# Another order of work between attention and the experts

## What was changed

The list behind attention is put in another order. The last Wo tiles, their layernorms and both routings come before most of the shared expert; the silu and the multiplication of the first two units of quarter 2 are taken out of their place (LATE) and put behind. Quarter 2 of the shared expert is finished, with its down products, before the experts; of quarter 3 only the first unit is, and its other three units and four down products go into experts 0 and 1. Statistics of the last four layernorms are taken by VectorE (bn_stats) instead of ScalarE. The identity expert's part of tiles 8 to 15 is worked out as a scale and shift of x1 from kept statistics, so the eight loads of layernorm rows for it fall away. GpSimd clears the gather tiles and reads the table back. The fourth set of weight buffers is dropped, experts 1, 4, ... and 2, 5, ... change sets, and the addition of expert 0's rows comes behind the last shared down product.

```diff
-NW = 4
-BUF = [0, 1, 2, 0, 1, 2, 0, 1, 2, 0, 1, 2, 0, 1, 3]
+NW = 3
+BUF = [(0, 2, 1)[e % 3] for e in range(NE)]
-WO_LAST = {1: [(0, 0), (0, 1)], 2: [(1, 0)], 3: [(1, 1)], 4: [(2, 0), (2, 1)], 5: [(3, 0)], 6: [(3, 1)]}
+WO_LAST = {1: [(0, 0), (0, 1)], 2: [(1, 0), (1, 1)], 3: [(2, 0), (2, 1)], 4: [(3, 0), (3, 1)]}
-LN2_LAST = {3: 0, 5: 1, 6: 2, 7: 3}
+LN2_LAST = {3: 0, 4: 1, 5: 2, 6: 3}
+LATE = ((("S", 2), 0), (("S", 2), 1))
@@ stages
-    out = [("T2", 11), ("lg", 2), ("g", s(2, 0)), ("wo", 12), ("rk", 2), ("u", s(2, 0)),
-           ("wo", 13), ("ln2", 12), ("g", s(2, 1)), ("ln2", 13), ("T2", 12), ("u", s(2, 1)),
-           ("wo", 14), ("T2", 13), ("ln2", 14), ("g", s(2, 2)), ("wo", 15), ("u", s(2, 2)),
-           ("ln2", 15), ("T2", 14), ("g", s(2, 3)), ("T2", 15), ("u", s(2, 3)), ("lg", 3),
-           ("g", s(3, 0)), ("rk", 3), ("u", s(3, 0)), ("sd", 8), ("g", s(3, 1)), ("sd", 9), ("u", s(3, 1)),
-           ("g", s(3, 2)), ("sd", 10), ("u", s(3, 2)), ("sd", 11), ("g", s(3, 3)), ("idx", 0), ("u", s(3, 3)),
-           ("T", 0)]
+    out = [("g", s(2, 0)), ("u", s(2, 0)), ("wo", 12), ("wo", 13), ("lg", 2), ("ln2", 12), ("g", s(2, 1)),
+           ("wo", 14), ("ln2", 13), ("T2", 12), ("wo", 15), ("ln2", 14), ("T2", 13), ("rk", 2), ("ln2", 15),
+           ("T2", 14), ("u", s(2, 1)), ("T2", 15), ("si", s(2, 0)), ("lg", 3), ("h", s(2, 0)), ("rk", 3),
+           ("si", s(2, 1)), ("h", s(2, 1)), ("g", s(2, 2)), ("u", s(2, 2)), ("g", s(2, 3)), ("u", s(2, 3)),
+           ("sd", 8), ("sd", 9), ("sd", 10), ("sd", 11), ("g", s(3, 0)), ("u", s(3, 0)), ("idx", 0), ("T", 0)]
     for e in range(NE):
...
-            if e == 0:
-                out.append(("sd", 12 + ic))
...
+        if e == 0:
+            out += [("g", s(3, 1)), ("u", s(3, 1))]
+        if e == 1:
+            for ic in (2, 3):
+                out += [("g", s(3, ic)), ("u", s(3, ic))]
+            out += [("sd", g) for g in range(12, 16)]
@@ shared_out, tiles 8 to 15
-                    DV(v.tensor_tensor(x1t(g)[:], x1t(g)[:], down, OP.add), f"sp{g}")
-                    v.wait_ge(s_l2r[m % 2], 16 * (m // 2 + 1))
-                    settle()
-                    DV(v.scalar_tensor_tensor(x1t(g)[:], l2r[m % 2][:], w15[:, g:g + 1], x1t(g)[:], OP.mult, OP.add),
-                       f"so{g}")
+                    DV(v.tensor_scalar(st2h[i][:, 0:1], st2h[i][:, 4:5], w15[:, g:g + 1], 1.0, OP.mult, OP.add))
+                    DV(v.tensor_scalar(st2h[i][:, 1:2], st2h[i][:, 5:6], w15[:, g:g + 1], None, OP.mult))
+                    settle()
+                    DV(v.tensor_scalar(x1t(g)[:], x1t(g)[:], st2h[i][:, 0:1], st2h[i][:, 1:2], OP.mult, OP.add))
+                    settle()
+                    v.wait_ge(s_pe, MS(f"t:sd{g}"))
+                    DV(v.tensor_tensor(x1t(g)[:], x1t(g)[:], down, OP.add), f"sp{g}")
@@ vector, new
+            def stats2(g):
+                settle()
+                for h in range(2):
+                    DV(v.bn_stats(bns[g % 2][:, h, :], x1t(g)[:, 512 * h:512 * (h + 1)]))
+                settle()
+                DV(v.bn_aggr(st2h[g - 8][:, 6:8], bns[g % 2][:].rearrange("p a b -> p (a b)")), f"st2_{g}")
@@ gpsimd
-            expert_w(2, 0)
+            expert_w(1, 0)
+            g_.wait_ge(s_pe, MS("t:T1_15"))
+            PL(g_.memset(xgz[0][:], 0.0), "xz0")
+            x1_low(g_)
+            g_.wait_ge(s_sc, MS("s:ln2n7"))
+            PL(g_.memset(xgz[1][:], 0.0), "xz1")
             for what, a in plan:
                 if what == "rk":
                     table(a)
+                    if a == S_LAST:
+                        g_.wait_ge(s_tb, 16 * 2 * NT)
+                        g_.wait_ge(s_pe, MS("t:wo15_1"))
+                        g_.dma_start(tabS[:].rearrange("p a c -> p (a c)"),
+                                     tab_d[0:NTAB, :].rearrange("(p a) c -> p (a c)", p=128)).then_inc(s_tab, 16)
+                elif what == "T2" and a == 15:
+                    expert_w(1, 1)
+                    expert_w(1, 2)
...
-                elif what == "sd" and a in (9, 11, 13):
-                    expert_w(1, (a - 9) // 2)
+                elif what == "sd" and a == 13:
+                    expert_w(2, 2)
+                elif what == "sd" and a == 15:
+                    rows_add(0)
                 elif what == "idx":
                     rows_in(0)
                     rows_in(1)
+                    expert_w(2, 0)
                     expert_w(2, 1)
-                    expert_w(2, 2)
                 elif what == "T":
+                    if a == 1:
+                        expert_w(3, 0)
+                        expert_w(3, 1)
                     if a + 2 < NE:
                         rows_in(a + 2)
+                elif what == "dn" and a == 0:
+                    expert_w(3, 2)
                 elif what == "dn":
                     rows_add(a)
```

More of the change, by code:

```diff
@@ L148, in build_one @@
     x1r = [x1r0, x1r1, x1r2]
-    par, _ = place("par_sb", [128, 40], F32)
+    par, o_par = place("par_sb", [128, 40], F32)
     cst, _ = place("cst_sb", [128, 80], F32)
@@ L159, in build_one @@
     st2 = [place(f"st2_{i}", [128, 8], F32)[0] for i in range(2)]
+    st2h = [place(f"st2h{i}", [128, 8], F32, None if i < 4 else o_par + 32 * (i - 4))[0] for i in range(8)]
     bns = [place(f"bns{i}", [128, 2, 6], F32)[0] for i in range(2)]
@@ L183, in build_one @@
     w_off = [[o_m1, o_m1 + 8192, o_m1 + 16384], [o_m0, o_m0 + 8192, o_m0 + 16384],
-             [o_a + 40960, o_b, o_b + 8192], [o_a, o_a + 8192, o_a + 16384]]
+             [o_a + 40960, o_b, o_b + 8192]]
     wt = [[place(f"wt{j}_{p}", [128, 4096], BF16, w_off[j][p])[0] for p in range(3)] for j in range(NW)]
@@ L195, in build_one @@
     xg = [place("xg0", [128, NTT, C], BF16, o_x + 4096)[0], place("xg1", [128, NTT, C], BF16, o_x1)[0]]
+    xgz = [place(f"xgz{j}", [128, NTT * C // 2], F32, o)[0] for j, o in enumerate((o_x + 4096, o_x1))]
     xgT, _ = place("xgT", [128, CC, CAP], BF16, o_x1 + 6144)
@@ L228, in xsrc, with st2t @@
         return x1r[g - 2] if g in (2, 3) else xr[g % 2]
+    def st2t(g):
+        return st2h[g - 8] if g >= 8 else st2[g % 2]
     def x1t(g):
@@ L250, in build_one @@
             turn_no[("ts", a)] = len(turn_no)
-        if what in ("ts", "sd"):
+        if what == "ts" or what == "sd" and a < 8:
             l2r_no[(what, a)] = len(l2r_no)
@@ L295, in w_free @@
             if f is None:
-                if BUF[e] == 3:
-                    eng.wait_ge(s_pe, MS(f"t:u{gn[(('S', 1), ICC - 1)]}"))
-                elif BUF[e] == 2 and p > 0:
+                if BUF[e] == 2 and p > 0:
                     eng.wait_ge(s_pe, MS("t:wo15_1"))
@@ L309, in w_next @@
         def w_next(what, a):
-            if what == "u" and a == (("S", 1), ICC - 1):
-                return [(BUF.index(3), p) for p in range(3)]
             if what == "u" and a[0][0] == "E" and a[1] % 2 == 1:
@@ L752, in place_rows @@
                 DV(v.tensor_tensor(slt[:, gs, :], slt[:, gs, :], kpt[:, gs, :], OP.mult))
-                DV(v.tensor_tensor(w15[:, gs].unsqueeze(2), okt[:, gs, 0:1], okt[:, gs, 1:2], OP.add))
+                DV(v.tensor_tensor(w15[:, gs].unsqueeze(2), okt[:, gs, 0:1], okt[:, gs, 1:2], OP.add), f"w15_{c}")
                 settle()
@@ L772, in shared_out @@
             def shared_out(g):
+                down = ps[:, 4:6, :].rearrange("p a b -> p (a b)")
+                if g >= 8:
+                    i = g - 8
+                    v.wait_ge(s_sc, MS(f"s:ln2n{g}"))
+                    v.wait_ge(s_dv, MS(f"v:w15_{g // 4}"))
+                    DV(v.tensor_scalar(st2h[i][:, 0:1], st2h[i][:, 4:5], w15[:, g:g + 1], 1.0, OP.mult, OP.add))
[5 more added lines that the diff above has]
+                    DV(v.tensor_tensor(x1t(g)[:], x1t(g)[:], down, OP.add), f"sp{g}")
+                    ms[f"v:so{g}"] = ms[f"v:sp{g}"]
+                    return
                 m = l2r_no[("sd", g)]
-                down = ps[:, 4:6, :].rearrange("p a b -> p (a b)")
                 v.wait_ge(s_pe, MS(f"t:sd{g}"))
-                if g >= 8:
-                    v.wait_ge(s_sc, MS(f"s:ln2n{g}"))
-                    DV(v.tensor_tensor(x1t(g)[:], x1t(g)[:], down, OP.add), f"sp{g}")
-                    v.wait_ge(s_l2r[m % 2], 16 * (m // 2 + 1))
-                    settle()
-                    DV(v.scalar_tensor_tensor(x1t(g)[:], l2r[m % 2][:], w15[:, g:g + 1], x1t(g)[:], OP.mult, OP.add),
-                       f"so{g}")
-                    return
                 n = acc_no("sd", g)
@@ L854, in _ @@
             for what, a in plan:
-                if what == "u":
+                if what == "h" or what == "u" and a not in LATE:
                     hmul(a)
@@ L859, in _ @@
                     x1add(a, 1)
+                    stats2(a)
                 elif what == "lg":
@@ L871, in _ @@
                 elif what == "idx":
[L872 to L876, removed]
                     v.wait_ge(s_tab, 16)
@@ L906, in first1, with ln_scale @@
```

(34 more changed lines are left out.)

## What the kernel has to compute

```python
# per core: x is [2048 tokens, 1024]
x = x + attn(layernorm(x))       # RWKV attention: k, v, r, a scan over time, then @ W_output
f = layernorm(x)                 # x + ffn(f) below
probs = softmax(f @ router_w + router_bias)
top_w, top_i = top_k(probs, 2)   # 16 experts; expert 15 is the identity
norm_w = top_w / (sum(top_w) + 1e-6)
routed = combine[:, 15:16] * f
for e in range(15):
    y = (silu(f @ gate_w[e]) * (f @ up_w[e])) @ down_w[e]
    routed = routed + combine[:, e:e + 1] * y
gate = causal_conv3(f, conv_w)   # 1024 -> 512
shared = (silu(gate) * (f @ shared_up_w)) @ shared_down_w
out = x + shared + routed
```

## Where the time went without the edit

| what | value |
|---|---|
| time, median of 3 runs | 886.6 us (885.97 to 888.75) |
| profiled execution, its own time | 891.53 us |
| its span in the trace (slowest core) | 889.4 us, cores 870.0 to 889.4 us |
| TensorE matmul busy | 672.9 us, 76% |
| VectorE / ScalarE / GpSimd busy | 419.5 / 325.6 / 204.1 us |
| DMA queue 0 (GpSimd's) | 88.95 MB, 62.0% of 16 engines |
| DMA queue 1 (SyncE's) | 41.09 MB, 15.5% |
| last table scatter begun | 422.20 us |
| TensorE waits over 4 us after 455 us | 4.47, 13.17, 12.99, 6.10, 7.61, 13.72 us |
| issue to landing, median: out<-x1r, 512 KB | 8.8 us |
| issue to landing, median: l2r<-ln_d, 256 KB, x24 | 11.6 us |
| issue to landing, median: wt<-ew, 1024 KB, x36 | 25.2 us |

### Profiler output for the unedited kernel

One profiled execution on the slowest core, in us unless ns is written; L12 is line 12 of the kernel. 1 busy time (PEld: TensorE's weight loads), 2 busy tenths in 40 slices (PEclk: granted clock), 3 DMA queues, 4 the chain that ended last, 5 costly groups with the idle time before them and its releaser, 6 DMA issues.

```text
span 889.4 us, 12186 instructions; the slowest of 8 cores (870.0 to 889.4 us)
## 1 busy us (share of the span) xinstructions
PE 672.9 (76%) x3848; PEld 341.7 (38%) x3848; DVE 419.5 (47%) x714; ACT 325.6 (37%) x586; POOL 204.1 (23%) x250
## 2 busy tenths in 40 slices
PE   1486597877868995889668799589855699999391
PEld 1142143333433442344234455344432355554240
DVE  3979978976998883305524222121212122222130
ACT  4383275677554565672012222121201022221020
POOL 1000000000006023303131523331513064431132
PEclk9999799988988996999869899879987799999796
DMA  8779577766649946912798998999799969999873
GB/s 178 143 135 172 71 156 134 154 112 129 120 95 199 183 95 111 167 34 69 162 194 218 205 195 159 192 211 196 118 198 195 211 108 158 175 179 176 172 131 61
DMA packets 34387, 135.05 MB, mean 152 GB/s; under 512 B 7256, under 2 KB 7384, under 8 KB 27024
## 3 DMA queue, kind: packets, MB, share of 16 engines
q0 software_dynamic: 19744, 88.95, 62.0%
q1 hardware_dynamic: 12272, 41.09, 15.5%
q10 hardware_dynamic: 2304, 4.20, 1.3%
HBM read 164.42 MB, written 45.95 MB: 237 GB/s over the span
## 4 chain that ended last, share of the span: by engine, by line
PE 32%; DMA 27%; DVE 18%; ACT 10%; issue 9%; POOL 1%; ACTq 0%; DVEq 0%; SPq 0%; POOLq 0%
DMA out<-ysb,idxS 20%; PE ps L473 7%; PE ps L566 5%; PE ps L482 4%; PE ps L502 4%; PE ps L395 4%; DMA out<-ysb 3%; DVE EV L679 3%; DVE mix L648 3%; DVE mix L644 3%; DVE PQ L673 3%; PE ps L427 2%; PE ps L526 2%; DMA xr<-x 2%; PE ps L499 2%
## 5 line engine op out<-in xcount | busy, mean ns | idle before, releaser
L395 PE MATMUL ps<-mix,wqkv 128*128 128x512 bf16 x768 | 184.9, 398 | 40.8 <-DVE mix L648 24.5
L395 PEld LDWEIGHTS ps<-mix,wqkv 128*128 128x128 bf16 x768 | 75.7, 101 | 139.6 <-issue 63.1
L566 PE MATMUL ps<-wt,hE 128*128 128x512 bf16 (+1 forms) x360 | 94.1, 398 | 9.7 <-ACT ysb L1014 6.3
L986 ACT ACTIVATE sg<-ps 128x320 f32<-128x320 f32 (+1 forms) x76 | 35.4, 469 | 176.6 <-PE ps L482 104.4
L1147 POOL DMA_INDIRECT out<-ysb,idxS x45 | 69.6, 1548 | 111.7 <-DMA out<-ysb 32.7
L482 PE MATMUL ps<-xgT,wt 128*128 128x320 bf16 x480 | 78.8, 309 | 11.9 <-ACT sg L986 11.0
L811 DVE TENSOR_SCALAR ysb<-ps,tabS 128x512 f32<-128x512 f32 (+1 forms) x45 | 33.7, 748 | 103.8 <-PE ps L566 66.3
L502 PE MATMUL ps<-xgT,wt 128*128 128x320 bf16 x480 | 77.2, 305 | 0.0
L427 PE MATMUL ps<-wo_sb,yT 128*128 128x512 bf16 x256 | 64.5, 402 | 15.8 <-DVE x1r L688 15.7
L1128 POOL DMA_INDIRECT xg<-ln_d,idxS x45 | 45.7, 1016 | 115.2 <-PE ps L547 104.6
L770 DVE TENSOR_TENSOR hE<-sg,ps 128x320 bf16<-128x320 f32 x60 | 28.9, 486 | 84.4 <-PE ps L502 80.5
(11 more groups left out here) (158 smaller groups left out, 912.1 us busy)
## 6 DMA issues: line engine op xcount, KB each, us to landing
wt<-ew POOLq DMA_DIRECT2D x36, 1024.0 KB, 25.2
wb_d<-ew POOLq DMA_DIRECT2D x9, 1024.0 KB, 13.7
wt<-wb_d SPq DMA_DIRECT2D x9, 1024.0 KB, 14.7
xr<-x SPq DMA_DIRECT2D x15, 512.0 KB, 7.6
wqkv<-wqkv POOLq DMA_DIRECT2D x8, 768.0 KB, 10.8
l2r<-ln_d SPq DMA_DIRECT2D x24, 256.0 KB, 11.6
x1r<-x SPq DMA_DIRECT2D x11, 512.0 KB, 9.3
out<-x1r SPq DMA_DIRECT2D x9, 512.0 KB, 8.8
```

The costliest lines, as they stand in the source:

```text
L395: mm = t.matmul(ps[:, bank, :], wqkv[:, d, b, kc, :], mix[s % 2][:, b, kc, :], start=(kc == 0), stop=(kc == CC - 1))
L566: mm = t.matmul(ps[0:w, 4 + h, :], hE[:, kc, o:o + w], w_dn(e)[:, kc, 512 * h:512 * (h + 1)], start=(kc == 0), stop=(kc == ICC - 1))
L986: SC(s_.activation(sg[n % 2][:, 0:w], ps[:, 2 * (n % 2), 0:w], AF.Silu), f"si{n}")
```

## Forecast, written ahead of the run

TensorE running out of work before the first expert, and DMA engines behind it, were taken as bounds; 27 us gained less 7 for the stall plus 2 for a denser mix gives 18 us: 868.6, predicted 868 us, range 854 to 884.

## Measured

Run time went up by 1.8%.

Ten runs of the changed kernel have a median of 916.29 us (903.08 to 944.67), ten of the kernel before beside them 890.1 us. The ratio is 1.0181, with a 95% interval of 1.0127 to 1.0234: slower, by 1.3 to 2.3%. The profiled execution took 907.42 us; its span on the slowest core is 906.1 us, the other cores 891.9 to 902.1. The forecast was 868 us.

A forecast was written before the change was run, and what follows sets the result against it.

The forecast's parts named there:

- 7 us paid for a stall: In the sum: the expert 1 ring stall of about 14 us, counted a third to a half because queued weight loads run on.
- That TensorE has room for the moved units, as the DMA engines set the pace of the experts: Experts 0 and 1: three moved shared units, 3 x 6.9 = 21 us, fit in TensorE because DMA engines set the pace later.
- First rows about 27 us earlier: Ahead of expert 0: first transpose of gathered rows near 425 us instead of 451.67, some 27 us earlier.
- The 19 us for the ranks: Before the experts: three convolutions and two ups now run behind the ranks, bringing these from 407.9 to about 388 us.
- The further 8 us from ranks to rows: Ranks to first transpose: table read back as soon as its scatters land, shortening this from 44 to about 36 us.
- TensorE busy up to the first rows: Between ranks and first transpose: 28 us of shared work keeps TensorE busy.
- A new stall behind expert 0's deferred addition: Third tile of expert 1, blocked by the ring: store 9, issue 2, landing 15, less 12 of work, about 14 us.
- The stronger way to be slower: Experts bound by ring and TensorE, not DMA: 27 gained, 21 and 14 paid, about 895 us; chance of slower 0.15.

## Review

### Why the prediction was wrong

The main cause of the measured loss is that the last part of the shared expert of quarter 3 was moved from ahead of the experts into experts 0 and 1, together with its stores and the addition of expert 0's rows. With that part put back in the changed kernel the ratio to before fell from 1.0181 to 1.0048; with that part alone added to the kernel before it rose to 1.0317 (1.0243 to 1.0391). In medians over the cores, the stretch from expert 0's rows to expert 3's grew from 76.2 to 108.5 us: 3 x (5.19 + 1.73) = 20.8 us of moved products (a convolution and an up product, from start to start), and 11.6 us more idle time of TensorE (10.6 to 22.2). In return the first rows came 12.0 us earlier. The forecast had 27 us gained here, the moved products free, and 7 us paid for a stall.

- **That TensorE has room for the moved units, as the DMA engines set the pace of the experts: wrong, and the step that turned the sign.** The DMA engines had been 1.01 busy from 650 to 705 us with TensorE at half, and this was read as the limit of all the experts. Where the units were put, there was no room: from 452 to 526 us of the kernel before TensorE is busy 64.73 of 74 us, and its idle time from expert 0's rows to expert 3's is 10.6 of 76.2 us. So 20.8 us more of products made the stretch that much longer. What came behind took about as long as before: from expert 3's rows to the last down product it is 326.6 us before and 327.7 us after.

  What binds that later stretch is not settled by this. TensorE idles 57.8 us in it in both kernels, and the DMA share is 0.94 before and 0.93 after (start and end, us, busy time and count of TensorE, its loads, VectorE, ScalarE and GpSimd, then clock, DMA share and GB/s; before, then after):

```profile
526.00:866.00 340.00, 270.50 (x1673) 149.00 (x1669) 77.40 (x120) 67.32 (x113) 107.69 (x98) 0.91 0.94 172
551.00:880.00 329.00, 269.95 (x1665) 148.29 (x1663) 77.42 (x120) 66.77 (x112) 106.36 (x97) 0.92 0.93 168
```

  Rate times time gives 58.5 MB before and 55.3 MB after, and 55.8 MB with quarter 3 wholly back (330 us at 169 GB/s). What the DMA engines had left undone shortly before (share 0.06 from 490 to 510 us of the changed kernel) had been made up by then, so the equal lengths do not say that these engines have room later.
- **First rows about 27 us earlier: mis-sized; measured 12.0 us (448.9 to 436.9).** The 19 us for the ranks came out as 14.3 (406.7 to 392.4), because the sum counted the products taken from ahead of the ranks and not what these products had covered: TensorE then idled 9.06, 5.16 and 2.84 us for the layernorms of the last tiles and for the ranks' inputs. The further 8 us from ranks to rows came out as a loss of 2.3 (42.2 before, 44.5 after), for the table was asked for at 412.96 us, but VectorE copied the row numbers out of it only at 434.53, behind four down products and a unit that come first in its list:

```profile
433.92 0.69 DVE L777 TENSOR_TENSOR hS<-sg,ps 128x512 bf16<-128x512 f32 x1 [5.76 <-PE ps L503]
434.53 0.18 DVE L890 CAST idxS<-tabS 128x45 int32<-128x45 f32 x1
```

  With the copy put before the last of these down products alone, the gathers began at 421.85 instead of 435.88 us and the rows came 7.9 us earlier. The Trainium skill ("TensorE: Matmul & The Clock Gate", Architectural detail) states that ScalarE and VectorE take their instructions strictly first in, first out; by that rule the copy waits behind the unit however early the table lands, and these rows agree.
- **TensorE busy up to the first rows: wrong.** The prediction's own numbers left a gap, as 28 us of products from 388 us on end near 416, 9 us short of the 425 forecast. Besides, the four down products of quarter 2 now stand behind one another and share one pair of banks: ahead of each TensorE idled 1.6 to 1.7 us, at the first for VectorE's multiplication, at the other three for VectorE to read the banks, which takes 1.22 us; before, units stood between them. The idle time ahead of the experts was 28.4 us, against 19.9 us. That is why this stretch became only 8.6 us shorter (103.3 to 94.7) with 20.8 us less to do; 2.1 us more went to a convolution at a lower clock.
- **A new stall behind expert 0's deferred addition: too large in size, in the wrong place, and its discount was wrong.** The forecast was 14 us at the third output tile of expert 1 (store 9, issue 2, landing 15, less 12 of work), counted at half because the DMA work would run on through it. Only the store was paid for: TensorE waited 5.47 us behind the first output tile, for the store of x1 tile 15, which took 7.45 us from issue to landing. The additions of expert 0's rows began at 528.36 us, and ScalarE wrote the third tile at 535.98 us, while TensorE was already at expert 2 without a wait. What the forecast had not named were the four down products in expert 1, 0.94 + 3 x 1.69 = 6.0 us. These 11.5 us were paid in full, and the DMA work did not run on: GpSimd stood 44.37 us at a weight load whose buffer still held x1 tiles waiting to be stored. The Trainium skill ("DMA: Bandwidth & Descriptors", Anatomy of one DMA) says that a wait on a semaphore is made by the issuing sequencer before dispatch, and not by the DMA engines; so one load that can't start holds back all behind it on that engine, and the DMA share of 0.06 from 490 to 510 us agrees. This hole itself cost TensorE nothing that the traces show: with the three units put back the share there was 0.54, and TensorE's idle time from expert 0's rows to expert 3's stayed at 23.0 us, against 22.2.
- **The stronger way to be slower: right in its main step.** It said that the experts are bound by TensorE and the ring, so that 21 and 14 us are paid, and gave 895 us. The 21 us were paid; of the 14 us 5.47 came from the ring and 6.0 from waits that it had not named; and where it took 27 us as gained, 12 were. The changed kernel's ratio of 1.0181 on the forecast's base of 886.6 us is 902.6 us.

The terms as measured close: 12.0 us gained, 20.8 and 11.6 us paid, a loss of 20.4 us, and the last down product starts 19.1 us later (853.7 to 872.8).

Of this, the moved part and its price are shown by putting it back and by adding it alone. How the price divides is less sure. With only the units back the ratio was 1.0139 (1.0104 to 1.0175), whose interval overlaps that of the whole change; in the traces the last down product came 9.3 us earlier by this, and 11.1 us earlier again with the down products, stores and row additions back too. These three were not taken apart. What makes the remaining 0.5% with quarter 3 wholly back is open; in the trace of that kernel the last down product starts 1.3 us earlier than before, and the earlier ranks gained little, as TensorE's idle time ahead of the experts was 20.7 us against 19.9 us.

### What to carry to other kernels

Before work is moved from behind a wait, count what the wait becomes without it: here 20.8 us of products left a stretch that became 8.6 us shorter, and joined one that grew by all of it and more. Whether a stage has room for work is read from TensorE's idle time in that very stage: here it was 10.6 us, and the busy DMA engines of a stretch 200 us later said nothing of it. That a late stage takes equally long in two kernels says what moved into the stage ahead costs; it says what binds the late stage only if different amounts of work are left for it. When a table or a load is asked for earlier, look at every engine's list for the instruction that takes it over: the oldest unfinished entry ahead of it sets the time.

### What was not expected of the hardware

The wait ahead of the ranks also cost clock. In the stretch from 380 to 400 us of the changed kernel (columns: busy time of TensorE, its loads, VectorE, ScalarE and GpSimd, then clock, DMA share and GB/s) the granted clock was 0.59 in the mean. Behind the three waits it was 0.50, the level of 1.2 GHz, and from 402 us on 1.00, the level of 2.4 GHz:

```profile
380.00:400.00 20.00, 10.18 (x79) 5.46 (x80) 5.34 (x39) 10.53 (x15) 8.15 (x10) 0.59 0.69 114
396.40:398.00 1.60, 1.60 (x13) 0.63 (x10) 1.36 (x8) 1.57 (x3) 0.00 (x0) 0.50 0.98 143
402.00:404.00 2.00, 2.00 (x11) 0.88 (x9) 0.00 (x0) 0.00 (x0) 1.47 (x2) 1.00 1.03 152
```

The convolution that followed took 7.48 us for 24 products, where one in the middle of steady work took 5.35 us:

```profile
396.47 7.48 PE L477 MATMUL ps<-ln2T,cwS 128*128 128x512 bf16 x24
...
405.51 5.35 PE L477 MATMUL ps<-ln2T,cwS 128*128 128x512 bf16 x24
```

So the waits of 9.06, 5.16 and 2.84 us took 2.1 us more behind them than they show as idle time. Also not expected was how alike the later experts are: 326.6, 327.7, 326.5, 329.5 and 327.3 us from expert 3's rows to the last down product in five kernels, although in the changed kernel the DMA share had fallen to 0.06 shortly ahead.
